# A float32 attention and feed-forward layer: x ahead of the weights, query weights converted on VectorE, two query projections side by side, and another order for the last tiles

### What does this kernel compute?

```python
# X is (1, 2048, 256), 16 heads of 16, INTER = 1024, all float32; the feed-forward weights are int8
Q, K, V = X @ Wq + bq, X @ Wk + bk, X @ Wv + bv          # split into 16 heads
attn = softmax(Q K^T / sqrt(16))                         # per head, 2048 x 2048
out = (attn V).transpose(0, 3, 2, 1).reshape(b, s, 256)  # the heads' index varies fastest
x = layernorm(X + out @ Wo + bo)
gate, up = silu((x @ w_gate) * s_gate), (x @ w_up) * s_up
x = layernorm(x + ((gate * up) @ w_down) * s_down)
```

### What does the change do?

Head: the first chunk of x goes first on both queues, with Wq behind it in two halves; everything else is issued after that chunk is there, the second chunk of x on both queues. Wq's high part is made by VectorE instead of ScalarE. The warming ahead of x is 8 matmuls on zeros instead of 24 transposes. The first two projections are those of the two query halves, their matmuls interleaved over two banks. VectorE clears the second slot after the key weights' low part instead of at the start, and the value weights are converted after the eighth projection. GpSimd's fill of ones in v_all moves behind its squares.

Tail: VectorE writes the negated mean without waiting for the power, and ScalarE multiplies it by the reciprocal deviation ahead of its norm.

```diff
@@ -287,15 +289,16 @@
 
             return 2 + u % 2 if u else 5
 
-        QK = [(c, k) for c in range(CH) for k in (0, 2, 1, 3)]
+        QK = [(c, k) for c in range(CH) for k in ((0, 2, 1, 3) if c else range(4))]
         NQK = len(QK)
         QK_BANKS = 4
         X_BANK = 6
-        WARM_BANK, WARM_BEFORE, WARM_BEHIND = 5, 24, 8
+        WARM_BANK, WARM_BEFORE, WARM_BEHIND = 5, 8, 8
 
         V_BANK = [4, 5, 2, 3, 4, 7, 6, 7]
         V_LATE = 6
         NORM_BANK = [6, 7, 0, 1]
+        WV_AT = 7
         LAST_SQUARES = NQK - 4
 
 
@@ -356,17 +359,24 @@
                 sp.dma_start(w_raw[:, i, :].rearrange("p (k n) -> p k n", k=KO),
                              w.rearrange("(k p) n -> p k n", p=P)).then_inc(w_loaded[i], 16)
 
+            def load_rows(j, d):
+                sp.dma_start(x_tok[UW * d:UW * (d + 1), TPC * j:TPC * (j + 1), :], x_view[j, d]
+                             ).then_inc(x_loaded[j], 16)
+
             def load_x(j):
                 for d in range(CH):
-                    sp.dma_start(x_tok[UW * d:UW * (d + 1), TPC * j:TPC * (j + 1), :], x_view[j, d]
-                                 ).then_inc(x_loaded[j], 16)
+                    load_rows(j, d)
 
             for d in range(2):
-                sp.dma_start(x_tok[UW * d:UW * (d + 1), 0:TPC, :], x_view[0, d]).then_inc(x_loaded[0], 16)
+                load_rows(0, d)
+            sp.dma_start(w_raw[:, 0, HID:KO * HID], Wq[P:KO * P, :]).then_inc(w_loaded[0], 16)
+
+            sp.wait_ge(x_loaded[0], 16 * CH)
             load_weight(1, Wk)
-            load_x(1)
+            for d in range(2):
+                load_rows(1, d)
+            load_x(2)
             load_weight(2, Wv)
-            load_x(2)
             load_x(3)
             sp.dma_start(bv_b[:], bv.partition_broadcast(P)).then_inc(bv_loaded, 16)
 
@@ -548,16 +557,16 @@
                 nc.gpsimd.memset(k_stack[0].bitcast(f32)[HALF * half:HALF * half + PROD, :, :], 1.0
                                  ).then_inc(ones_ready, 1)
                 pool.wait_ge(ones_ready, half + 1)
-
-            pool.wait_ge(w_ready, 3)
-            nc.gpsimd.memset(v_all[:, :, :, HD:VW], 1.0).then_inc(v_ones, 1)
-
             for n in range(LAST_SQUARES):
                 c, k = QK[n]
                 part = part_of(c, k, 0).bitcast(f32)
                 pool.wait_ge(hi_ready, n + 1)
                 nc.gpsimd.tensor_tensor(squares[:, k, c * CW:(c + 1) * CW], part, part, ALU.mult
                                         ).then_inc(squares_pool, 1)
+
+
+            pool.wait_ge(w_ready, 3)
+            nc.gpsimd.memset(v_all[:, :, :, HD:VW], 1.0).then_inc(v_ones, 1)
 
             pool.wait_ge(norms_ready, 3)
             nc.gpsimd.partition_all_reduce(norm_all[:], norm_qk[:], P, MAX_ACROSS).then_inc(norms_reduced, 1)
@@ -609,10 +618,13 @@
 
         @block.scalar
         def _(act):
-            act.dma_start(w_raw[:, 0, :].rearrange("p (k n) -> p k n", k=KO),
-                          Wq.rearrange("(k p) n -> p k n", p=P)).then_inc(w_loaded[0], 16)
-            for d in range(2, CH):
-                act.dma_start(x_tok[UW * d:UW * (d + 1), 0:TPC, :], x_view[0, d]).then_inc(x_loaded[0], 16)
+            def load_rows(j):
+                for d in range(2, CH):
+                    act.dma_start(x_tok[UW * d:UW * (d + 1), TPC * j:TPC * (j + 1), :], x_view[j, d]
+                                  ).then_inc(x_loaded[j], 16)
+
+            load_rows(0)
+            act.dma_start(w_raw[:, 0, 0:HID], Wq[0:P, :]).then_inc(w_loaded[0], 16)
             act.dma_start(bq_c[:], bq.rearrange("(k p) -> p k", p=P),
                           allow_slow_non_contiguous=True).then_inc(bias_loaded, 16)
             act.dma_start(bk_c[:], bk.rearrange("(k p) -> p k", p=P),
@@ -620,9 +632,13 @@
 
             act.wait_ge(warm_ready, 1)
             nc.scalar.activation(warm[:], minus_half[:], ACT.Exp).then_inc(warm_ready, 1)
+            act.wait_ge(x_loaded[0], 16 * CH)
+            load_rows(1)
+
 
             def hi_of_w(i):
                 act.wait_ge(w_loaded[i], 16)
+                act.wait_ge(w_hi_ready, i)
                 nc.scalar.copy(w_hi[:, i, :, :] if i < 2 else wv_hi[:], w_raw[:, i, :].rearrange("p (k n) -> p k n", k=KO)
                                ).then_inc(w_hi_ready, 1)
 
@@ -633,10 +649,8 @@
                     nc.scalar.copy(xt_hi[:, ko, c * CW:(c + 1) * CW], ps[:, X_BANK + ko, :]
                                    ).then_inc(xt_hi_ready, 1)
 
-            hi_of_w(0)
             hi_of_x(0)
             hi_of_w(1)
-            hi_of_w(2)
 
             for n, (c, k) in enumerate(QK):
                 b_c = bq_c if k < 2 else bk_c
@@ -651,6 +665,8 @@
                                          ).then_inc(squares_act, 1)
                 if n % 4 == 1 and c + 1 < CH:
                     hi_of_x(c + 1)
+                if n == WV_AT:
+                    hi_of_w(2)
 
 
             act.wait_ge(v_psum, V_LATE)
@@ -698,10 +714,15 @@
                 for d in range(2, CH):
                     act.dma_start(out_view[LAST, d, :, i, :], out_tmp[UW * d:UW * (d + 1), i, :]).then_inc(stored, 16)
 
+
             for i in range(TPC - 1):
                 act.wait_ge(tail_mean, i + 1)
+                act.wait_ge(tail_rstd, i + 1)
+                nc.scalar.activation(neg_mean[:, TPC + i:TPC + i + 1], neg_mean[:, i:i + 1], ACT.Identity,
+                                     scale=rstd[:, i:i + 1]).then_inc(tail_shift, 1)
+                act.wait_ge(tail_shift, i + 1)
                 nc.scalar.activation(out_tmp[:, i, :], r_tmp[:, i, :], ACT.Identity, scale=rstd[:, i:i + 1],
-                                     bias=neg_mean[:, i:i + 1]).then_inc(tail_normed, 1)
+                                     bias=neg_mean[:, TPC + i:TPC + i + 1]).then_inc(tail_normed, 1)
                 if i:
                     act.wait_ge(tail_normed, i + 1)
                     store_half(i)
@@ -718,11 +739,15 @@
                 instruction.then_inc(dve_step, 1)
                 dve.wait_ge(dve_step, steps[0])
 
+            nc.vector.memset(warm_in[:], 0.0).then_inc(zero_ready, 1)
             nc.vector.memset(shift[:].bitcast(i32), 0).then_inc(zero_ready, 1)
-            for slot in range(NSLOT):
+
+            def clear_rows(slot):
                 for half in range(2):
                     nc.vector.memset(q_slot[slot][HALF * half:HALF * half + PROD, :, :].bitcast(i32), 0
                                      ).then_inc(zero_ready, 1)
+
+            clear_rows(0)
 
             def lo_of_w(i):
                 dve.wait_ge(w_hi_ready, i + 1)
@@ -730,17 +755,21 @@
                 nc.vector.tensor_tensor(lo, w_raw[:, i, :].rearrange("p (k n) -> p k n", k=KO), hi.bitcast(f32),
                                         ALU.subtract).then_inc(w_ready, 1)
 
-            def lo_of_x(c):
-                for ko in range(KO):
+            def lo_of_x(c, parts=range(KO)):
+                for ko in parts:
                     dve.wait_ge(xt_hi_ready, KO * c + ko + 1)
                     nc.vector.tensor_tensor(xt_lo[:, ko, c * CW:(c + 1) * CW], ps[:, X_BANK + ko, :],
                                             xt_hi[:, ko, c * CW:(c + 1) * CW].bitcast(f32), ALU.subtract
                                             ).then_inc(xt_ready, 1)
 
+            dve.wait_ge(w_loaded[0], 16 * KO)
+            nc.vector.tensor_copy(w_hi[:, 0, :, :], w_raw[:, 0, :].rearrange("p (k n) -> p k n", k=KO)
+                                  ).then_inc(w_hi_ready, 1)
+            lo_of_x(0, range(1))
             lo_of_w(0)
-            lo_of_x(0)
+            lo_of_x(0, range(1, KO))
             lo_of_w(1)
-            lo_of_w(2)
+            clear_rows(1)
 
             for n, (c, k) in enumerate(QK):
                 b_c = bq_c if k < 2 else bk_c
@@ -750,6 +779,8 @@
                                                ).then_inc(lo_ready, 1)
                 if n % 4 == 1 and c + 1 < CH:
                     lo_of_x(c + 1)
+                if n == WV_AT:
+                    lo_of_w(2)
 
             for b in range(2):
                 dve.wait_ge(norms_psum, b + 1)
@@ -784,7 +815,7 @@
                     nc.vector.tensor_scalar(row, row.bitcast(f32), bound_neg[HALF * half:HALF * half + 1, 0:1], None,
                                             ALU.add).then_inc(bound_ready, 1)
 
-            dve.wait_ge(zero_ready, 1 + 2 * NSLOT)
+            dve.wait_ge(zero_ready, 2 + 2 * NSLOT)
             dve.wait_ge(norms_ready, 4)
             write_bound(0)
             for p in range(3, V_LATE):
@@ -1068,26 +1099,19 @@
                 dve.wait_ge(tail_aggr, i + 1)
                 nc.vector.tensor_scalar(var_eps[:, i:i + 1], mean_var[:, i, 1:2], EPS, None, ALU.add
                                         ).then_inc(tail_var, 1)
-
-
-            def tail_mean_of(i):
-
-                dve.wait_ge(tail_rstd, i + 1)
-                nc.vector.scalar_tensor_tensor(neg_mean[:, i:i + 1], mean_var[:, i, 0:1], -1.0, rstd[:, i:i + 1],
```

(63 more changed lines are left out.)

### What does the profiler show before the change?

One profiled execution on the slowest core, in us unless ns is written; L12 is line 12 of the kernel. 1 busy time (PEld: TensorE's weight loads), 2 busy tenths in 40 slices (PEclk: granted clock), 3 DMA queues, 4 the chain that ended last, 5 costly groups with the idle time before them and its releaser, 6 DMA issues.

```text
span 594.1 us, 10873 instructions
## 1 busy us (share of the span) xinstructions
PE 584.3 (98%) x4096; PEld 247.8 (42%) x4096; DVE 459.2 (77%) x836; ACT 505.2 (85%) x614; POOL 47.4 (8%) x47
## 2 busy tenths in 40 slices
PE   8999999999999999999999999999999999999995
PEld 7884222222222223223222322222222227988875
DVE  6678888989888867687686668888868696686875
ACT  4539999999999999999999999999999995163352
POOL 6600000000000000000000000003000001102023
PEclk9999999999999999999999999999999999999999
DMA  9466948212303020111211010111010000101102
GB/s 219 61 107 84 126 63 105 29 26 35 86 11 70 8 34 9 31 15 26 62 16 29 11 30 11 30 46 32 9 32 7 7 5 8 41 1 36 36 1 71
DMA packets 36185, 24.72 MB, mean 42 GB/s; under 512 B 24930, under 2 KB 30946, under 8 KB 35538
## 3 DMA queue, kind: packets, MB, share of 16 engines
q1 hardware_dynamic: 34740, 23.29, 23.0%
q10 hardware_dynamic: 1392, 0.72, 0.5%
HBM read 6.56 MB, written 4.33 MB: 18 GB/s over the span
## 4 chain that ended last, share of the span: by engine, by line
PE 97%; DVE 1%; DMA 0%; issue 0%; ACT 0%; POOL 0%; POOLq 0%
PE ps L1289 42%; PE ps L1261 29%; PE ps L1362 10%; PE ps L1131 6%; PE ps L1394 5%; PE ps L1316 2%; PE ps L1102 1%; DVE attn_q L834 1%; PE ps L1336 1%; PE ps L1117 1%; PE ps L1319 1%; DMA out<-out_tmp 0%; DVE xt_lo L736 0%; PE ps L1163 0%; DVE neg_mean L1076 0%
## 5 line engine op out<-in xcount | busy, mean ns | idle before, releaser
L668 ACT ACTIVATE probs<-ps 128x1024 f32<-128x1024 f32 (+1 forms) x512 | 442.9, 1093 | 12.0 <-PE ps L1261 11.6
L1289 PE MATMUL ps<-probs,v_all 128*17 128x512 f32 x1910 | 268.9, 598 | 0.9
L1261 PE MATMUL ps<-q_slot,k_stack 51*128 51x512 f32 x1024 | 196.4, 456 | 0.0
L1261 PEld LDWEIGHTS ps<-q_slot,k_stack 51*128 51x128 f32 x1024 | 84.4, 184 | 219.2 <-ACT probs L668 204.6
L908 DVE TENSOR_SCALAR bits<-ps 128x512 int32<-128x512 f32 x69 | 47.5, 689 | 32.6 <-PE ps L1261 31.3
L1289 PE MATMUL ps<-poly,v_all 128*17 128x512 f32 x138 | 71.3, 598 | 0.0
L687 ACT ACTIVATE sg<-ps,sgate_c 128x512 f32<-128x512 f32 x32 | 22.0, 688 | 49.3 <-PE ps L1362 49.3
L1289 PEld LDWEIGHTS ps<-probs,v_all 128*17 128x17 f32 x1910 | 33.6, 95 | 59.9 <-issue 45.8
L932 DVE SCALAR_TENSOR_TENSOR poly<-poly,bits 128x512 f32<-128x512 f32 x69 | 49.3, 714 | 7.2
L928 DVE SCALAR_TENSOR_TENSOR poly<-poly,mant 128x512 f32<-128x512 f32 x69 | 47.7, 692 | 2.4
L919 DVE SCALAR_TENSOR_TENSOR poly<-mant 128x512 f32<-128x512 f32 x69 | 47.2, 684 | 0.0
(11 more groups left out here) (101 smaller groups left out, 447.9 us busy)
## 6 DMA issues: line engine op xcount, KB each, us to landing
q_slot<-qy SPq DMA_DIRECT2D x64, 64.0 KB
k_stack<-k_part SPq DMA_DIRECT2D x12, 256.0 KB
at_dram<-attn_q SPq DMA_DIRECT2D x64, 34.0 KB
at<-at_dram SPq DMA_DIRECT2D x8, 272.0 KB, 2.9
q_slot<-qy SPq DMA_DIRECT2D x64, 32.0 KB
x_tok<-in_L_attn_X SPq DMA_DIRECT2D x14, 128.0 KB, 5.6
k_stack<-k_part SPq DMA_DIRECT2D x12, 128.0 KB
out<-out_tmp SPq DMA_DIRECT2D x12, 128.0 KB, 2.2
```

The source lines that it names most:

```text
L668: nc.scalar.activation(probs[:, slot_of(g), first:2, :].rearrange("p a b -> p (a b)"), ps[:, 2 * ring + first:2 * ring + 2, :].rearrange(" ...
L1261: last = nc.tensor.matmul(ps[:, 2 * ring + half, :], k_stack[s % QUADS][base:base + ROWS, p, kt * P:(kt + 1) * P], q_slot[slot][base:base ...
L1289: last = nc.tensor.matmul(ps[32 * hh:32 * hh + VW, ACC, :], v_all[:, tiles[hh], NQ * (s % QUADS) + hh, :], prob, start=(kt == 0), stop=(kt ...
```

### How fast was the old version?

| what | before |
|---|---|
| median of 3 runs | 595.54 us (595.34 to 595.89) |
| the profiled execution's own time | 596.11 us |
| its span | 594.1 us |
| mean granted clock | 0.998 |
| PE (TensorE matmul) busy | 584.3 us, 98% |
| ACT (ScalarE) busy | 505.2 us, 85% |
| DVE (VectorE) busy | 459.2 us, 77% |
| POOL (GpSimd) busy | 47.4 us, 8% |

### What did the forecast say?

TensorE, busy 98% of the span, was taken to bound nearly the whole kernel, so head and tail savings pass through. Head 1.2 us plus tail 0.35 us gave 594.0 us, range 592.9 to 595.4.

### Did it help?

The edit hardly moved the run time (-0.19%).

| what | before | after |
|---|---|---|
| median of 22 runs each | 595.65 us (595.34 to 596.46) | 594.60 us (594.29 to 594.88) |
| profiled execution's own time | 596.11 us | 594.52 us |
| its span | 594.1 us | 592.6 us |
| PE busy | 584.3 us | 582.2 us |
| end of the last store issues on ScalarE's queue, in the trace | 592.44 us | 590.94 us |

The ratio of the times is 0.9981, with a 95% interval of 0.9975 to 0.9987: 1.05 us faster, by the interval 0.8 to 1.5 us. The two profiled executions lie 1.59 us apart, just beyond that. The profiled execution of the kernel before took 596.11 us, 0.46 us more than its median, and that of the changed kernel 594.52 us, 0.08 us less than its own.

A forecast was written before the change was run, and what follows sets the result against it.

The forecast's parts named there:

- the band below it: Whole kernel: a time within 0.2% of the kernel before, chance 0.28.
- Warming held TensorE until 7.2 us although x was there by about 6: Head, before: 24 warming transposes hold TensorE until 7.2 us, though x, issued at 1.3 and 1.8, lands in 4.4 us.
- x alone lands near 4.5 us, Wq near 5: Head: with these landings, query projections end about 10.7 us and key projections start near 11.6 instead of 13.28, 1.7 us earlier.
- VectorE takes part back: Head: VectorE's clears and low parts let the fifth projection start near 14.9 us instead of 16.11, 1.2 us gained.
- The tail is worth 0.35 us: Tail: third tile's statistics come 0.6 us earlier; after ScalarE's added instruction and queued stores, 0.3 to 0.4 reaches the last stores.
- The way to the other side: Head: Wk and second x land 2.5 us later, or the clock stays low under first projections: 596.8 us; slower 0.10.

### Why was the prediction right in its direction and half a microsecond too large?

The measured outcome is 1.05 us faster; forecast were 594.0 us, 1.55 us faster, in a range of 592.9 to 595.4. The forecast gave 0.62 to a gain of over 0.2%; the measured 0.19% lies just inside the band below it, which had 0.28.

**The cause.** The head is built around a first chunk of x that goes over the queues alone and is there at 4.87 us, where it had landed at about 6.7 beside the weights; TensorE turns it at 5.00 us instead of 7.01, does the queries, for which only Wq is needed, while Wk is on its way, and starts the fifth projection at 14.78 us instead of 16.11. From there to the end none of its waits is longer than 0.2 us, so 1.31 to 1.33 us of it are still there at the last attention copy (492.17 against 493.48 us) and at the first scale of the last chunk (581.54 against 582.87). With the tail put back alone the kernel took 594.45 us (before, on the same chip, 595.74), so the gain is the head's. With the first two projections one after the other it took 594.29 us (before: 595.84), and with the long warming put back 595.00 us (before: 595.97): neither the interleaving nor the shorter warming carries it. The shorter warming alone, in the old order of loads, cost 2 us (597.75 against 595.74 us). By elimination the gain lies in the rest of the head. What was not taken apart in it are the order of loads and what was moved along with it: the conversion of Wq on VectorE, of Wv behind the eighth projection, and the queries ahead of the keys. One trace does not fit this well: with the long warming back, an execution of 595.74 us turned x at 7.01 us and started the fifth projection at 15.87, only 0.24 us earlier than the kernel before; why the median of that kernel still gains 1 us is open.

**Warming held TensorE until 7.2 us although x was there by about 6: wrong in size.** I had added the median landing of 4.4 us to ScalarE's issues. What counts is the last of four pieces: it took 4.9 us and was there at about 6.7, so the warming held TensorE by at most 0.5 us. With the short warming in the old order of loads the last piece landed at 7.88 us, TensorE stood 3.12 us and turned x at the slower pace. The long warming mostly covered the wait for x. In the sum this did no harm, as the change shortens both.

**x alone lands near 4.5 us, Wq near 5: nearly.** x landed at 4.87 us and VectorE, which had waited for Wq, began on it at 5.62. TensorE was nevertheless ahead of the forecast, with the first two projections done at 9.58 us instead of about 10.7, since x was turned at the quick pace already (1.06 us for eight transposes where I had 1.8). The keys started at 11.09 instead of 11.6 us.

**VectorE takes part back: right, to 0.1 us.** Forecast was the low part of x at 14.9 us and a gain of 1.2 us; measured 14.78 and 1.33. TensorE's extra lead was worth nothing for this reason. The chain there is x's landing, Wk's landing (3.59 us), its two parts, two clears of 0.91 us, two low parts of queries, the low part of x. With the two clears spread into VectorE's idle time the kernel took 593.61 us, 2.4 us under the kernel before on the same chip (595.97); with both put behind all sixteen low parts the fifth projection started 1.16 us earlier than in the changed kernel, but the clears then held up the norms' maximum, and the time was 594.80 us.

**The tail is worth 0.35 us: half of it.** The trace shows 0.17 us (7.61 us from first scale to last stores instead of 7.78). VectorE did get free earlier: the third tile's power started 5.55 us after the first scale instead of 6.37, 0.8 us earlier where I had 0.6. But it was done at 587.64 us, and ScalarE's queue was still issuing the second tile's stores until 588.09; then came the small instruction (0.29 us), and the norm started 0.88 us after the power instead of 0.23.

**The way to the other side, Wk and the second x 2.5 us late or the clock low under the first projections: not so.** VectorE had Wk's low part at 9.84 us, where I had 9.8, and the second x was turned at 10.27 us, behind 0.56 us of waiting; the matmuls of the first projections ran at the quick pace in this trace (0.62 us for two). Yet Wk's wait for x does stand in the chain: with Wk issued ahead of it nine of twelve executions had a median of 593.74 us, and three took 597.72 to 597.91. The 596.8 us that I gave this way do not come out of 594.0 and 2.5, which make 596.5; no row gives the rest.

**What the sum lacked.** Head and tail as measured, 1.33 and 0.17 us, make the 1.5 us between the traces; I had 1.55. The 0.5 us missing to the measured 1.05 are the trace that I started from: that execution took 596.11 us where the median is 595.65, and I took what its rows give off the median. In it the 24 warming transposes ran at the slower pace to the end (5.38 us, 224 ns each; 130 ns each later). That other executions of the kernel before are quicker for that reason is argued, not shown.

### What carries over to other kernels?

Where an engine is full from some microsecond on to the end, look for the first instruction after which it never waits again, and count a change at the start by that instruction alone; what is won ahead of it (here 2.2 us at the key projections) may fall to another engine's queue. And look again after each gain: with the clears behind the low parts the fifth projection came 1.16 us earlier, but the first scores, at 42.25 us instead of 42.55, only 0.3. Small work that is needed late, like a clear, belongs where its engine idles: ahead of the first low part it cost about 1 us, and behind the last as much. And compare a gain of a few tenths of a per cent with the median, not with the one execution that the profile shows.

### What did the runs show of the hardware?

The pace of TensorE in the first microseconds differs between executions of the same code. Up to the turn of x the changed kernel and the one with the spread clears are the same, yet the eight transposes took 1.06 us in one and 1.94 us in the other (weight loads of 140 ns in the one and up to 230 in the other), though both had warmed from 1.1 us to 4.7 or 4.9 us. The row PEclk reads 9 (90% or more) from the first slice in all of these, and the granted clock of the changed kernel's first 5.4 us is 1.00; only the durations, in a ratio of 1.8, show the pace. That it is the lower of the clock's two levels, 1.2 GHz instead of 2.4, fits them but stands in no row. The Trainium skill, "TensorE: Matmul & The Clock Gate", section "Part 1: The HAM clock gate", has the moment at which the clock rises vary from run to run, and these traces agree. In the run with the short warming alone the transposes were slow (1.94 us) after 3.12 us without work, and the quick pace came only at 13.9 us, in the kernel before by 8.3 us. That the pause made the pace fall is not shown: the warming ahead of it had run at the slower pace as well (3.78 us, as long as in the run with the spread clears).

Loads of the same size and order land at different times: with the same head, x at 4.60 and 4.87 us and Wk 3.31 and 3.59 us after its issue, which moves the fifth projection by 0.56 us. In the old order of loads the last piece of x landed at about 6.7 us in one trace and at 7.88 in another.
